# Graph attention layer on eight cores: where projections, reciprocals' transposes and GpSimd's side work stand in the slots

**Trace summary.** How to read it: one execution, slowest core, us unless ns; L and a number is a source line. 1 busy time by engine, 2 the same in 40 slices (tenths; PEclk the granted TensorE clock), 3 DMA queues, 4 the chain that set the end, 5 groups by cost and what they waited for, 6 DMA issues and landing times.

```text
span 249.0 us, 4982 instructions; the slowest of 8 cores (240.8 to 249.0 us)
## 1 busy us (share of the span) xinstructions
PE 213.6 (86%) x1733; PEld 152.7 (61%) x1733; DVE 153.7 (62%) x391; ACT 162.3 (65%) x380; POOL 89.7 (36%) x88
## 2 busy tenths in 40 slices
PE   6559799999994899993999997969999966999964
PEld 6457486776753566763767674647666543766643
DVE  2573867199847676865269565865568691669024
ACT  2274675488865797775469786967696885597220
POOL 2361413026332024446232238493229622024400
PEclk9999899999999799996799999999999985899989
DMA  6998145725786495949672794979295868630004
GB/s 142 281 347 237 49 134 111 179 84 113 228 200 224 145 228 155 276 136 252 143 194 80 154 311 134 253 155 331 57 285 120 241 148 275 148 110 0 3 0 168
DMA packets 29777, 42.54 MB, mean 171 GB/s; under 512 B 1964, under 2 KB 16312, under 8 KB 29752
## 3 DMA queue, kind: packets, MB, share of 16 engines
q1 hardware_dynamic: 29752, 42.22, 62.0%
HBM read 25.43 MB, written 16.78 MB: 170 GB/s over the span
## 4 chain that ended last, share of the span: by engine, by line
PE 58%; issue 9%; POOL 6%; DMA 5%; DVE 4%; ACT 3%; SPq 0%; DVEq 0%; POOLq 0%; ACTq 0%
PE work L690 22%; PE value L817 10%; PE ring L788 9%; PE score L777 8%; PE ring L690 4%; DMA blocks_t<-moved 3%; DMA moved<-blocks 2%; DVE probs L571 2%; POOL res L327 2%; PE ring L750 2%; POOL attn L342 2%; ACT probs_t L476 1%; ACT probs L466 1%; DVE attn L607 1%; PE score L825 1%
## 5 line engine op out<-in xcount | busy, mean ns | idle before, releaser
L571 DVE CUSTOM_DVE_ANT_0 probs<-score,mask_q 128x512 f32<-128x512 f32 x128 | 80.7, 685 | 51.2 <-PE score L777 44.4
L466 ACT ACTIVATE probs<-probs,top 128x512 f32<-128x512 f32 x128 | 92.0, 723 | 5.4 <-DVE top L571 5.4
L476 ACT COPY probs_t<-ring 128x512 f32<-128x512 f32 x64 | 37.1, 581 | 39.2 <-PE ring L788 39.0
L788 PE MATMUL ring<-identf,probs 128*128 128x128 f32 x288 | 43.3, 296 | 0.5 <-ACT probs L466 0.3
L788 PEld LDWEIGHTS ring<-identf,probs 128*128 128x128 f32 x288 | 33.7, 150 | 14.9 <-issue 9.3
L777 PE MATMUL score<-qk 32*128 32x512 f32 x384 | 31.7, 432 | 9.4 <-DVE top L571 9.4
L586 DVE STREAM_TRANSPOSE blocks<-probs 128x512 f32<-128x512 f32 x56 | 36.4, 687 | 3.3 <-DMA moved<-blocks 3.3
L817 PE MATMUL value<-blocks_t,v_sb 128*32 128x256 f32 x256 | 32.4, 397 | 3.3 <-DMA blocks_t<-moved 3.3
L817 PE MATMUL value<-probs_t,v_sb 128*32 128x256 f32 x256 | 32.4, 398 | 0.0
L777 PEld LDWEIGHTS score<-qk 32*128 32x128 f32 x384 | 16.4, 186 | 21.9 <-issue 17.2
L357 POOL CAST qk<-full 128x512 fp32r<-128x512 f32 x14 | 8.7, 619 | 55.5 <-ACT full L459 55.4
(11 more groups left out here) (118 smaller groups left out, 343.9 us busy)
## 6 DMA issues: line engine op xcount, KB each, us to landing
moved<-blocks SPq DMA_DIRECT2D x28, 512.0 KB, 6.2
blocks_t<-moved SPq DMA_DIRECT2D x56, 256.0 KB, 5.9
x_sb<-in_x_dram SPq DMA_DIRECT2D x12, 256.0 KB, 5.9
probs<-in_L_gnn_Wq_dram SPq DMA_DIRECT2D x2, 512.0 KB, 8.3
probs<-in_L_gnn_Wk_dram SPq DMA_DIRECT2D x1, 1024.0 KB, 11.5
res<-in_adj_dram SPq DMA_DIRECT2D x4, 256.0 KB, 9.7
probs_t<-in_L_gnn_Wv_dram SPq DMA_DIRECT2D x1, 1024.0 KB, 14.7
res<-in_x_dram SPq DMA_DIRECT2D x4, 256.0 KB, 6.2
```

Of the source, the lines that this page charges most:

```text
L466: act.activation(probs[:, n % 2, j, :], probs[:, n % 2, j, :], ACT.Exp, bias=top[:, n, j:j + 1], scale=-1.0, accum_out=sums[:, n, j:j + 1] ...
L476: act.copy(probs_t[:, (n // 2) % 2, j - 2, :, (n % 2) * P:(n % 2 + 1) * P], ring_bank_of(item)[:, :].rearrange("p (c n) -> p c n", c=T)).t ...
L571: dve.tensor_tensor_reduce(probs[:, n % 2, j, :], score_bank[j][:, :], mask_q[:, n % T, :], -SCALE, POS_MAX, ALU.add, ALU.min, top[:, n, j ...
L788: mm = pe.transpose(to[:, c * P:(c + 1) * P], probs[:, n % 2, j, c * P:(c + 1) * P], identf[:, :])
```

**Old kernel.**

| | us |
|---|---|
| median of 3 runs (lowest, highest) | 250.67 (248.42, 251.47) |
| the profiled execution, its own time | 250.8 |
| its span, slowest of 8 cores (all cores) | 249.0 (240.8 to 249.0) |
| TensorE matmuls busy | 213.6 (86%) |
| ScalarE busy | 162.3 (65%) |
| VectorE busy | 153.7 (62%) |
| GpSimd busy | 89.7 (36%) |
| granted TensorE clock, mean of that core | 0.945 |

**Reference program.**

```
# per graph: x (512, 512), adj (512, 512) of 0/1; 16 heads of 32
h = jnp.maximum(_layernorm(x, axis=-1), 0.0)
q, k, v = heads(h @ Wq + bq), heads(h @ Wk + bk), heads(h @ Wv + bv)
scores = jnp.einsum('bhqd,bhkd->bhqk', q, k) * scale
scores = jnp.where(adj[:, None] == 0, -jnp.inf, scores)
attn = jax.nn.softmax(scores, axis=-1)
out = jnp.einsum('bhqk,bhkd->bhqd', attn, v)
x = x + out.transpose(0, 2, 1, 3).reshape(b, s, D_MODEL) @ Wo + bo
```

**Patch.** The projections of `WORK_AT` are placed anew: v of tile 2 comes out of the side items into a slot of its own, slots 8, 9, 14, 24 and 28 have none, and q and k of unit 5 are made in slots 17 and 18. The transposes of the reciprocals (`d`) stand behind the slot's projection, on ScalarE their copy ahead of the slot's transposed copies, and at the end ahead of the last values. GpSimd's additions of `bo` are done one tile in each of slots 8 to 11 and 25 to 28, and Wo is split one chunk in each of slots 18 to 21. Wo's load is issued behind slot 17's block store in place of slot 16's, the second graph's residual load behind slot 23's in place of slot 20's, and all stores of the output behind the last block store. The layer norm of the second graph comes two slots later. The first projections of q and k take all products with high parts first, then the low part of h, then the low part of the weights; ScalarE casts Wq behind two of the four row tiles.

```diff
--- before.py
+++ after.py
@@ -33,10 +33,10 @@
 
 
 
-WORK_AT = {0: ("q", 1), 1: ("k", 1), 2: ("v", 3), 3: ("q", 2), 4: ("k", 2), 5: ("q", 3), 6: ("k", 3),
-           9: ("q", 4), 10: ("k", 4), 11: ("v", 4), 12: ("v", 5), 13: ("q", 5), 14: ("k", 5), 15: ("v", 6),
-           16: ("v", 7), 17: ("q", 6), 18: ("k", 6), 20: ("q", 7), 21: ("k", 7), 22: ("o", 0), 23: ("o", 1),
-           24: ("o", 2), 25: ("o", 3), 29: ("p", 0), 30: ("p", 1), 31: ("p", 2)}
+WORK_AT = {0: ("q", 1), 1: ("k", 1), 2: ("v", 2), 3: ("v", 3), 4: ("q", 2), 5: ("k", 2), 6: ("q", 3),
+           7: ("k", 3), 10: ("q", 4), 11: ("k", 4), 12: ("v", 4), 13: ("v", 5), 15: ("v", 6), 16: ("v", 7),
+           17: ("q", 5), 18: ("k", 5), 19: ("q", 6), 20: ("k", 6), 21: ("q", 7), 22: ("k", 7), 23: ("o", 0),
+           25: ("o", 1), 26: ("o", 2), 27: ("o", 3), 29: ("p", 0), 30: ("p", 1), 31: ("p", 2)}
 WORK = [("q", 0), ("k", 0)] + [WORK_AT[n] for n in sorted(WORK_AT)]
 
 
@@ -50,7 +50,7 @@
 
 
 
-SIDE_AT = {1: [("v", 0)], 2: [("v", 1), ("v", 2)], 7: [("h", 4), ("h", 5)], 8: [("h", 6), ("h", 7)]}
+SIDE_AT = {2: [("v", 0)], 3: [("v", 1)], 8: [("h", 4), ("h", 5)], 9: [("h", 6), ("h", 7)]}
 for _u in range(UNITS - 1):
     SIDE_AT.setdefault(4 * _u + 5, []).append(("d", _u))
 
@@ -69,9 +69,11 @@
 RING = ring_order()
 ACT_COPIES = (2, 3)
 VECTOR_COPIES = (0, 1)
-OUTPUT_WEIGHTS_AT = {18: (0, 1), 19: (2, 3)}
-STATS_AT = {2: (0, 1), 3: (2, 3)}
-APPLY_AT = {4: (0, 1), 5: (2, 3)}
+OUTPUT_WEIGHTS_AT = {18: 0, 19: 1, 20: 2, 21: 3}
+RESIDUAL_AT = {8: 0, 9: 1, 10: 2, 11: 3}
+LAST_RESIDUAL_AT = {25: 0, 26: 1, 27: 2, 28: 3}
+STATS_AT = {4: (0, 1), 5: (2, 3)}
+APPLY_AT = {6: (0, 1), 7: (2, 3)}
 WEIGHTS_HI = {"q": 2, "k": 3, "v": 4}
 VECTOR_CHUNKS = {"q": 1, "k": 3, "v": 2}
 
@@ -160,7 +162,7 @@
             sem, ["value_done", "recip_ready", "recip_spread", "recip_copied"])
         attn_scaled, attn_biased, attn_hi_ready, attn_ready = map(
             sem, ["attn_scaled", "attn_biased", "attn_hi_ready", "attn_ready"])
-        output_hi_done = sem("output_hi_done")
+        output_hi_done, first_applied = map(sem, ["output_hi_done", "first_applied"])
         blocks_ready = sem("blocks_ready")
         blocks_out = [sem(f"blocks_out{i}") for i in range(2)]
         blocks_in = [[sem(f"blocks_in{i}_{quad}") for quad in range(T)] for i in range(2)]
@@ -290,17 +292,15 @@
                 if n == 10:
                     sp.wait_ge(ring_full, ring_number(("h", 7)) + 1)
                     load_adj(1)
-                if n == 16:
+                if n == 17:
                     sp.wait_ge(mask_ready, 2 * T)
                     sp.dma_start(staged("o"), Wo.rearrange("(c p) n -> p c n", p=P)).then_inc(w_in["o"], DMA)
-                if n == 20:
+                if n == 23:
                     sp.wait_ge(w_split["o"], T)
                     load_residual(1)
-                if n >= 25:
-                    store(0, n - 25)
-            store(0, T - 1)
-            for t in range(T):
-                store(1, t)
+            for b in range(B):
+                for t in range(T):
+                    store(b, t)
             sp.wait_ge(out_stored, B * T * DMA)
 
         @block.gpsimd
@@ -320,12 +320,11 @@
                 pool.tensor_tensor(w_lo[name][:, chunks, :], staged(name)[:, chunks, :], w_hi[name][:, chunks, :],
                                    ALU.subtract).then_inc(w_split[name], 1)
 
-            def residual_bias(b, landed, ready):
+            def residual_bias(b, t, landed, ready):
                 pool.wait_ge(bo_in, DMA)
                 pool.wait_ge(landed, T * DMA)
-                for t in range(T):
-                    pool.tensor_tensor(residual(b)[:, t, :], residual(b)[:, t, :], bo_all[:, :],
-                                       ALU.add).then_inc(ready, 1)
+                pool.tensor_tensor(residual(b)[:, t, :], residual(b)[:, t, :], bo_all[:, :],
+                                   ALU.add).then_inc(ready, 1)
 
             def spread_reciprocals(u):
 
@@ -379,28 +378,27 @@
             for n in range(SLOTS):
                 if n - 1 in WORK_AT:
                     work(WORK_AT[n - 1])
-                if n == 4:
-
-                    pool.wait_ge(ln_step, (3 * T + 1) + (2 * T + 1))
+                if n == 6:
+
+                    pool.wait_ge(ln_step, 2 * (2 * T + 1))
                     pool.tensor_tensor(rstd[:, :], var_eps[:, :], minus_half[:, :], ALU.pow).then_inc(rstd_ready, 1)
                 if n >= T and n % T == 0:
                     spread_reciprocals(n // T - 1)
                 if n >= 7 and n % T == 3:
                     attention_tail((n - 7) // T)
-                if n == 11:
-                    residual_bias(0, res_in, res_ready)
+                if n in RESIDUAL_AT:
+                    residual_bias(0, RESIDUAL_AT[n], res_in, res_ready)
                 if n in OUTPUT_WEIGHTS_AT:
 
+                    c = OUTPUT_WEIGHTS_AT[n]
                     pool.wait_ge(w_in["o"], DMA)
                     pool.wait_ge(work_full, WORK.index(("v", 7)) + 1)
-                    for c in OUTPUT_WEIGHTS_AT[n]:
-                        pool.tensor_copy(w_hi["o"][:, c, :], staged("o")[:, c, :]).then_inc(output_hi_done, 1)
-                    for c in OUTPUT_WEIGHTS_AT[n]:
-                        pool.wait_ge(output_hi_done, c + 1)
-                        pool.tensor_tensor(w_lo["o"][:, c, :], staged("o")[:, c, :], w_hi["o"][:, c, :],
-                                           ALU.subtract).then_inc(w_split["o"], 1)
-                if n == 24:
-                    residual_bias(1, last_res_in, last_res_ready)
+                    pool.tensor_copy(w_hi["o"][:, c, :], staged("o")[:, c, :]).then_inc(output_hi_done, 1)
+                    pool.wait_ge(output_hi_done, c + 1)
+                    pool.tensor_tensor(w_lo["o"][:, c, :], staged("o")[:, c, :], w_hi["o"][:, c, :],
+                                       ALU.subtract).then_inc(w_split["o"], 1)
+                if n in LAST_RESIDUAL_AT:
+                    residual_bias(1, LAST_RESIDUAL_AT[n], last_res_in, last_res_ready)
             work(WORK_AT[SLOTS - 1])
 
         @block.scalar
@@ -482,8 +480,9 @@
                 act.wait_ge(attn_biased, u + 1)
                 act.copy(attn_parts(u // G)[0][:, u % G, :], attn[:, u % 2, :]).then_inc(attn_hi_ready, 1)
 
-            weights_hi("q")
             for t in range(T):
+                if t == 2:
+                    weights_hi("q")
                 act.wait_ge(h_full, t + 1)
                 rows_hi(t, score_bank[t])
             weights_hi("k")
@@ -494,6 +493,9 @@
             for n in range(SLOTS):
                 if n - 1 in WORK_AT:
                     work(WORK_AT[n - 1])
+                for item in SIDE_AT.get(n - 1, []):
+                    if item[0] == "d":
+                        side(item)
                 if n > 0:
                     copy_transposed(n - 1, 2)
                 exponential(n, 0)
@@ -501,7 +503,8 @@
                     copy_transposed(n - 1, 3)
                 exponential(n, 1)
                 for item in SIDE_AT.get(n, []):
-                    side(item)
+                    if item[0] != "d":
+                        side(item)
                 exponential(n, 2)
                 if n >= 8 and n % 4 == 0:
                     attention_hi((n - 8) // 4)
@@ -520,7 +523,7 @@
         @block.vector
         def _(dve):
             def row_stats(b, tiles):
-                before = b * (3 * T + 1)
+                before = b * (2 * T + 1)
                 if b > 0:
                     dve.wait_ge(x_in, T * DMA)
                 for t in tiles:
@@ -606,18 +609,28 @@
                 wait(dve, attn_ready, u - 1)
                 dve.tensor_tensor(attn[:, u % 2, :], value_bank[:, :], recip_t[:, :], ALU.mult).then_inc(attn_scaled, 1)
 
+            def first_apply(t):
+                dve.tensor_scalar(x_sb[:, t, :], x_sb[:, t, :], moments[:, t, 0:1], rstd[:, t:t + 1],
+                                  ALU.subtract, ALU.mult).then_inc(first_applied, 1)
+
             row_stats(0, (0, 1))
             dve.wait_ge(ln_step, 4)
             dve.tensor_scalar(var_eps[:, 0:2], moments[:, 0:2, 1], EPS, None, ALU.add).then_inc(first_var, 1)
-            row_stats(0, (2, 3))
+            dve.wait_ge(first_x_in[2], DMA)
+            dve.bn_stats(stats[:, 2, :], x_sb[:, 2, :]).then_inc(ln_step, 1)
+            dve.wait_ge(first_rstd, 1)
+            for t in (0, 1):
+                first_apply(t)
+            dve.wait_ge(first_x_in[3], DMA)
+            dve.bn_stats(stats[:, 3, :], x_sb[:, 3, :]).then_inc(ln_step, 1)
+            dve.wait_ge(ln_step, 6)
+            for t in (2, 3):
+                dve.bn_aggr(moments[:, t, :], stats[:, t, :]).then_inc(ln_step, 1)
             dve.wait_ge(ln_step, 2 * T)
             dve.tensor_scalar(var_eps[:, 2:4], moments[:, 2:4, 1], EPS, None, ALU.add).then_inc(ln_step, 1)
-            dve.wait_ge(first_rstd, 1)
-            for t in range(T):
```

(47 more changed lines are left out.)

**Forecast.** TensorE's stream was taken to set the pace where the change acts, VectorE and ScalarE in empty slots. 5 + 2 + 2 + 1 - 5 = 5 us gained, 250.7 to about 245.7 us, between 240.5 and 252 us.

**Effect.** The kernel now needs 0.87% more time.

The changed kernel takes 252.88 us (median of 20 runs), the kernel before 250.81 us (20 runs). The ratio is 1.0087, 95% interval 1.0054 to 1.012: slower by 0.9%, where 2% faster was forecast. The profiled execution of the changed kernel took 250.5 us. Some executions of any of these kernels run slower at a lower granted clock on some cores, so every ratio here is taken from the other executions alone, while a median is over all.

What follows compares the result with a forecast made beforehand.

Steps and rivals of the forecast that it cites:

- the size of the new wait: Scores of slot 20 start near 162 instead of 157 us, behind k's split: 3 to 7 us, say 5, lost.
- When the load is issued: Wo's load, behind slot 17's block store, can be issued only at about 152 us, where before it was 139.98.
- How long it takes: Wo's load, issued at about 152 us, lands at about 159 us.
- Cast, subtraction and split behind it: GpSimd's work in slot 18 after Wo lands, ahead of the scores of slot 20: adds 3.8 us.
- The prediction's way to the other side: Wo lands later still, GpSimd's queue backs up into unit 6's q and k and the reciprocals; wait 12 us and more, end 253.
- The reciprocals' waits: Three waits of the reciprocals' transposes for GpSimd, 6.6 us in all, longest 3.9, are removed: 5 us back.
- The first projections: At the start, high parts first fill TensorE's 2.6 us wait for Wq's low part, same for Wk: 2 us gained.
- The end: Reciprocals' transposes ahead of the last values spare the copy and scaling a 2.2 us wait: 2 us back.
- A filled slot: One more slot filled with a projection gives about 1 us.

**Why the prediction was wrong.**

**The main cause.** The changed kernel is 0.9% slower because GpSimd waits for Wo, from 140.6 to 154.8 us, with the split of k of unit 5 behind that wait in its program, and TensorE cannot start the scores of slot 20 until that split: it waits 9.7 us. With Wo's load put back behind slot 16's block store, and nothing else changed (the early load, in what follows), the kernel takes 241.95 us, 0.9697 of the kernel before, in place of 1.0087: the wait and what follows it cost about 9.8 us, more than all that the change gains (about 7.6 us, 3% of 250.8).

**The step that failed: the size of the new wait.** The prediction named this wait and its mechanism, an odd slot where the queue first waits for the block stores, and then GpSimd's fixed order, and priced it at 5 us. It was 9.7 us. From slot 18's first scores to slot 20's the changed kernel took 21.2 us, with the early load 11.9 us. The parts of the price:
- When the load is issued was right on the slowest core: about 6.8 us behind slot 18's first scores (137.55 and 144.31), as forecast. On the other seven cores it was 6.3 to 9.5 us.
- How long it takes was wrong: 7 us were put in, and on the slowest core it took 10.5 us, which is 3.5 us of the miss. The trace of before already had 10.5 us for it, from issue at 139.98 to first use at 150.48, and 10.3 to 11.2 us on its eight cores. That a later load would be quicker did come true on the seven other cores, 8.6 to 9.5 us, but by less than was put in. No run here shows why.
- Cast, subtraction and split behind it, 3.8 us forecast, were 3.9 us (154.82 to 158.72). But 152, 7 and 3.8 us add up to 162.8, where the forecast had the scores start "near 162": most of 1 us was lost in rounding.
- The clock was left out of the sum. TensorE came back at a granted clock of 0.50, and slot 20 took 8.13 us in place of the 6.83 us of the run without the wait: 1.3 us more. On the half clock after a stop the Trainium skill ("TensorE: Matmul & The Clock Gate", Part 1, "What's actually happening") says that a monitor of how busy the array has been sets a gate, and names half rate as its lower state; the row at 0.50 agrees.

The Trainium skill ("DMA: Bandwidth & Descriptors", "Anatomy of one DMA — SWDGE (gpsimd) path") says that a wait on a semaphore happens on the sequencer that issues, ahead of dispatch. The rows of SyncE's queue agree: nothing was issued between the block store that ended at 137.9 us and the reads at 142.54, and Wo's load stood behind both.

**How the miss divides.** The forecast was 5 us gained and 2.1 us were lost. Of these 7.1 us about 4.8 are the wait (9.8 in place of 5) and about 2.4 the gains (7.6 in place of 10, with 5.5 to 9.7 by the interval). The prediction's way to the other side ended at 253 us, which is near the 252.88 us measured, but partly by luck: it had a wait of 12 us and more, with GpSimd's backlog reaching q and k of unit 6 and the reciprocals. The wait was 9.7 us, and TensorE's list has none for those; the gains were smaller instead.

**Loads late, in themselves.** The late load with Wo's split one slot later in GpSimd's program took 243.92 us (0.9765), and GpSimd did not wait for Wo at all. So what costs most is that GpSimd asks too early, ahead of work that TensorE needs, not that the load lands late. In the kernel before, with that load alone moved, the time went to 256.43 us (1.0283): there the split of k had been done long before, and the stop reached TensorE through the attention tail, an exponential (4.3 us) and the reciprocals (3.6 us).

**The gains.** The forecast counted 10 us; without the wait 7.6 us came.
- The reciprocals' waits, 5 us forecast: slot 13, with the longest of them, went from 11.44 to 5.12 us, and from 10.8 to 11.6 us to 5.1 to 5.4 us over the eight cores. With the four residual additions in one go again TensorE waits 3.0 us there and the slot takes 8.38 us, so dealing them out is about half of it. This term was right in kind and rather too small.
- The first projections, 2 us: on the mean of the cores the first scores start 1.5 us earlier (25.3 to 23.7), but on the slowest core of the profile 1.8 us later than on that of before. Two cores (5 and 6) had their row tiles late; TensorE idled, fell to a clock of 0.50 and took 4.5 and 4.2 us for 40 warm-up products in place of 2.4. With the old start, in the kernel before, four cores took 2.8 to 4.0 us for the same products, so this is no cost of the new start; a gain at the start just reaches the time only where the latest core has it. Nor does the latest core always set the time: in the run with Wo's split one slot later the slowest core had started its scores at 22.5 us. The size of this term in the time was not settled: with the old start and the early load the kernel took 244.53 us (ratio 0.9717 to 0.9875), with the new one 241.95 us (0.9615 to 0.978).
- The end, 2 us: from slot 31's scores to the last instruction it takes 20.3 us in place of 24.5. The wait of 2.2 us is gone, and the products behind it run at 0.23 us each, where many took 0.43 us at the half clock.
- A filled slot, 1 us: not seen by itself. Two projections that stood in earlier slots stand in slots 26 and 27 now, which were empty. These two slots took 8.2 us before, 11.2 us in the changed kernel, where no wait is listed in them, and 14.5 us with the early load, where 3.0 us of waits for VectorE and for block DMAs are. So about 3 us of the lead at slot 26 was work put off, and no gain.
- Not foreseen: putting ScalarE's copy of the reciprocals one slot later makes TensorE wait 2.3 us in slot 29, where the block transposes share the banks. With the early load and this copy in its own slot the time falls from 241.95 to 238.95 us. Between slots 26 and 31 the lead of the kernel with the early load over the one before shrinks from 11.6 to 4.6 us: 6.3 us go in slots 26 and 27 as told, 1.8 us in slot 29, and slot 28 gives 1.1 us back.

**What to carry to other kernels.**

On an in-order engine a wait for a load is priced with all that stands behind it: look up which work there another engine needs next, and put the wait behind that work. When a load moves in a queue, take its issue time from the queue's own waits and its duration from the rows of the same load on every core, not a shorter one that should follow from less traffic, and add the half-clock stretch behind any stop of TensorE. Look at every core, too, before a gain at the start goes in the sum. When projections move to later slots, a lead taken in between is partly work put off.

**What the runs showed of the hardware.**

The load of Wo (1 MB), from its issue to its first use by an engine that waited for it, took 9.2 to 11.9 us on the cores of the five kernels that issue it behind slot 16's block store (medians of a kernel 9.9 to 10.5), and 8.6 to 10.5 us on those of the two that issue it behind slot 17's and wait for it (medians 8.8 and 9.3). So the same load was 0.6 to 1.7 us shorter at the later place, at the medians, and differed by up to 2.7 us between the cores of one execution; no run shows why. On core 5 of the changed kernel TensorE waited 2.15 and then 1.84 us between row tiles, the granted clock read 0.50 from about 12 us, and the 40 warm-up products behind cost 2.1 us more (4.47 beside 2.40) than on cores where it had stayed at 1.00.
